# A four-direction scan network on one core: softplus keeps its exponential in SBUF, and the projection's wait changes

## The chip, the cores and the metric

The kernel runs on one core of a Trainium2 chip. The metric is the device time in microseconds of one execution of the whole program, from one launch. Engines are named as in the profile: PE is TensorE, DVE is VectorE, ACT is ScalarE, POOL is GpSimd, SP is SyncE, which issues most of the DMAs.

## The reference

Four images of 64x64 positions and 192 channels go through four layers. Layers 0 to 2 are selective scans in four directions; the fourth layer has no scan. Of a scan layer only this matters here: an inner width of 384 channels, a state of 16 numbers a channel, and for each of four directions a recurrence over 4096 positions, whose step size is a softplus:

```python
delta = softplus(delta + bias)           # one step size per channel and position
dA = exp(dt[..., None] * A)              # decay of each of the 16 states
h = dA * h + dt * B * u                  # the recurrence
y = einsum('bkdn,bkn->bkd', h, C)        # sum over the 16 states
```

All data are float32. softplus(z) is computed by the kernel as relu(z) + min(ln(1 + exp(-|z|)) + 2^-23, exp(-|z|)).

## The kernel before, in words

A hardware loop runs over the 4 images. For each it builds the four layers one after another: `norm_conv` (norm, input projection, depthwise convolution, projection to dt, B and C), then for layers 0 to 2 `scan` and `out_gated`, for layer 3 `out_proj`. All engines meet at a barrier between them.

`scan` is where the change lies. It goes through 4 passes k (directions; k = 0 and 2 by rows, called even, k = 1 and 3 by columns, called odd), in each through 8 chunks of 512 positions, and in each chunk through 3 channel blocks d of 128 channels. One (chunk, block) is called a unit here: 96 units in a scan, 12 scans in the program. A unit has 8 pairs g of state columns. For each pair:

- PE (`inputs`, L813) writes dt * u * B of both states of the pair into two of four PSUM banks;
- ACT (`make_decays`, L936) writes the decays exp(dt * a) of the two states into SBUF;
- DVE (`scans`, L1029) runs two scans of 512, which read a decay in SBUF and an input in PSUM and write a ring of four pairs in SBUF;
- ACT (`keep_last`, L925) keeps the last column, called carry;
- POOL (`weigh`, L1066) multiplies both results of the pair, 128x1024, by C; it waits for that carry;
- PE (`sums`, L827) transposes the products and sums them over the states into PSUM.

Beside this, in each unit, the dt of the next unit is made. Its steps stand at fixed places among the pairs, given by constants: PE's z matmul (`project_dt`, L788) at pair 1; ACT's relu and abs of z (`softplus_in`, L891 and L892) at pair 2; ACT's exp and ln (`softplus_log`, L897 and L900) at pair 3; DVE's minimum and addition (`make_dt`, L1005 and L1010) after the scans of pair 3; POOL's dt * u (`make_dtu`, L1056) after its product of pair 3; PE's transposes of that (L795) at pair 6. Also at pair 3, ACT copies the previous unit's sum (`keep_yT`, L945), and at pair 4, in the first block of a chunk, it issues two DMAs for the next chunk's B (`spread`, L240). Each engine goes through its own list strictly in order. `keep_last` of a pair stands in ACT's list two pairs later: that of pair 2 after `softplus_log` and `keep_yT`, that of pair 3 after the decays of pair 4 and `spread`.

The first dt of a scan (one unit in 96) is made in `norm_conv` (L447, L450, L530 to L535), which the change leaves alone.

z has one PSUM bank, `Z_BANK`. Before the change the exp is written back into it, the minimum too, and so the bank is in use from the z matmul to the addition. `sp_t` is a tile of three slots of 512 in SBUF: slot 0 takes relu(z), slot 1 |z|, slot 2 the ln. Two operations outside the scans are read for comparison: in `out_gated`, `sum_y` (L1251, L1253) adds on the DVE and `centre` (L1257) subtracts a mean in PSUM, while POOL adds squares (L1313, L1315); in `out_proj` the same are L1480 and L1483 on the DVE and L1532 and L1535 on POOL. In `norm_conv`, L477 is a convolution tap on the DVE. L1184 is an exp from SBUF to SBUF on ACT.

Of the kernel before, what the change touches and what calls it, by code (L numbers as in the profile page):

```python
# [21 lines left out]
ACT = mybir.ActivationFunctionType  # L22
# [30 lines left out]
LN_SLACK = 2.0 ** -23  # L53
# [15 lines left out]
def wait(eng, sem, value):  # L69

    if not (isinstance(value, int) and value <= 0):
        eng.wait_ge(sem, value)


def build(nc, x_in, ident_in, group_in, ones_in, w_in, w_out, w_xp, w_dt, vecs, out):
# [3 lines left out]
    with ctx:  # L79
# [33 lines left out]
        dt = regB[:, o:o + 2 * T].rearrange("p (q t) -> p q t", q=2); o += 2 * T  # L113
# [3 lines left out]
        sp_t = regB[:, o:o + 3 * T].rearrange("p (s t) -> p s t", s=3); o += 3 * T  # L117
# [28 lines left out]
        ps = ctx.enter_context(nc.psum_tensor("ps", [P, 8, T], F32))  # L146
# [104 lines left out]
        def wait_even(eng):  # L251

            for q in range(2):
                eng.wait_ge(even_stored[q], NCH // 2 * EVEN)
# [418 lines left out]
        def scan(l, b):  # L673
# [6 lines left out]
            Y_BANK, Z_BANK, T_BANK = 4, 6, 7  # L680
            LAST = chunk_of(K - 1, NCH - 1, NCH // 2 - 1)

            def chunks(eng, step):


                for k in range(K):
                    before = chunk_of(k - 1, NCH - 1, NCH // 2 - 1) if k else None
                    after = chunk_of(k + 1, 0, 0) if k + 1 < K else None
                    c = [chunk_of(k, n, n // 2) for n in range(NCH)]
                    for n in range(NCH):  # L690
                        step(c[n], c[n - 1] if n else before, c[n + 1] if n + 1 < NCH else after, n % 2)
# [7 lines left out]
            def following(this, after, d):  # L699

                return (this, d + 1) if d + 1 < NDB else after and (after, 0)
# [7 lines left out]
            def unit(c, d):  # L709
                return c[3] * NDB + d  # L710

            def half(c, d, g):
                return (c[3] * NDB + d) * PAIRS + g

            def par_of(c, par, this, d):

                return (par + (c is not this) + d) % 2

            with nc.Block(no_gpsimd_drain=True) as block:
# [59 lines left out]
                def _(pe):  # L779
                    def project_dt(c, d):  # L780
                        k, n, _, S = c

                        wait(pe, dt_made, unit(c, d))
                        if d == 0:
                            if k > 1:
                                pe.wait_ge(dw_loaded, (k - 1) * 16)
                            pe.wait_ge(dts_loaded, (S + 1) * 16)
                        nc.tensor.matmul(ps[:, Z_BANK, :], dt_w[0:R + 1, k % 2, d * P:(d + 1) * P],  # L788
                                         dts[0:R + 1], start=True, stop=True).then_inc(z_mm, 1)
# [71 lines left out]
                    def step(this, before, after, par):  # L861
                        k, n, _, S = this
                        for d in range(NDB):
                            nxt = following(this, after, d)
                            for g in range(PAIRS):
                                inputs(this, d, g, (par + d) % 2, par)
                                if nxt and g == PE_Z:
                                    project_dt(*nxt)
                                if (old := behind(this, before, d, g, PE_LAG)):
                                    sums(*old, par_of(old[0], par, this, old[1]))  # L870
                                if g == PE_SKIP and (old := behind(this, before, d, 0, PAIRS)):
                                    start_y(old[0], old[1], par_of(old[0], par, this, old[1]))
                                if g == PE_Y and (old := behind(this, before, d, 0, PAIRS)):
                                    turn_y(old[0], old[1], par_of(old[0], par, this, old[1]))
                                if nxt and g == PE_TR:
                                    pe.wait_ge(dtT_made, unit(this, d) + 1)
                                    turn_dtu(*nxt)
# [7 lines left out]
                def _(act):  # L885
# [8 lines left out]
                    def softplus_log(c, d):  # L894
                        U = unit(c, d)
                        act.wait_ge(sp_abs, 2 * U + 2)
                        nc.scalar.activation(ps[:, Z_BANK, :], sp_t[:, 1], ACT.Exp,  # L897
                                             scale=-1.0).then_inc(sp_exp, 1)
                        act.wait_ge(sp_exp, U + 1)
                        nc.scalar.activation(sp_t[:, 2], ps[:, Z_BANK, :], ACT.Ln,  # L900
                                             bias=1.0).then_inc(sp_ln, 1)

                    def keep_turned(c, d, up):
# [96 lines left out]
                @block.vector  # L1000
                def _(dve):
                    def make_dt(c, d, up):
                        U = unit(c, d)
                        dve.wait_ge(sp_ln, U + 1)
                        nc.vector.scalar_tensor_tensor(ps[:, Z_BANK, :], sp_t[:, 2], LN_SLACK, ps[:, Z_BANK, :],  # L1005
                                                       ALU.add, ALU.min).then_inc(sp_half, 1)
                        dve.wait_ge(sp_half, U + 1)

                        wait(dve, a_made, 2 * PAIRS * (U - 1))
                        nc.vector.tensor_tensor(dt[:, up, :], ps[:, Z_BANK, :], sp_t[:, 0],  # L1010
                                                ALU.add).then_inc(dt_made, 1)

                    def scans(c, d, g):
                        k, n, _, S = c
                        J = half(c, d, g)
                        b = ps[:, 2 * (g % 2):2 * (g % 2) + 2, :].rearrange("p i (t s) -> p s (i t)", s=2)
                        dve.wait_ge(b_made, J + 1)

                        wait(dve, yT_mm, J - RING + 1)
                        if J == 1:  # L1020
                            wait_even(dve)
                        begun = isinstance(n, int) and n == 0
                        if not begun:
                            dve.wait_ge(carried, J - NDB * PAIRS + 1)
                        for s in range(2):
                            dve.wait_ge(a_made, 2 * J + s + 1)
                            way = slice(None) if k < 2 else slice(None, None, -1)
                            at = 2 * g + s
                            nc.vector.tensor_tensor_scan(  # L1029
                                ring[:, g % RING, s, way], decays[:, g % 2, s, way], b[:, s, way],  # L1030
                                0.0 if begun else carry[:, d, at:at + 1], ALU.mult, ALU.add).then_inc(scanned, 1)

                    def step(this, before, after, par):
                        for d in range(NDB):
                            nxt = following(this, after, d)
                            for g in range(PAIRS):
                                scans(this, d, g)
                                if nxt and g == DVE_DT:  # L1040
                                    make_dt(*nxt, par_of(nxt[0], par, this, nxt[1]))
                    chunks(dve, step)
# [579 lines left out]
```

## Time and profile before

| | |
|---|---|
| median of 3 runs | 27,995.89 us (27,990.83 to 27,998.6) |
| the profiled execution | 27,997.93 us, span 27,996.2 us |
| PE busy | 26,574.5 us, 95% of the span |
| DVE busy | 25,757.7 us, 92% |
| POOL busy | 23,396.5 us, 84% |
| ACT busy | 19,561.3 us, 70% |
| granted clock of PE, mean | 0.981 |
| PE's clock in the 40 slices of the span | 9 tenths or more in all |

The page of a profile has the busy time of each engine, the groups of instructions by line with their mean duration and the idle time of the engine just before them, and what ended that idle time. A record's duration runs from where the engine takes the instruction up to its end; it holds time in which the instruction stands on the engine and can't go on. Records of one engine that follow each other overlap by up to 0.1 us. The timeline merges equal instructions that follow one another and gives their count; the first number is the start in the span. POOL's durations are rough. A wait's releaser is inferred.

### The profile page before, as it was taken

Reading aid. Unit: us, or ns where it says so; the run is one execution under the profiler, and the core shown is the slowest. Engines: PE = TensorE matmul, PEld = TensorE weight load, DVE = VectorE, ACT = ScalarE, POOL = GpSimd, SP = SyncE. Lnnn points to the kernel's source line nnn. Section 1 sums busy time; section 2 is a strip of 40 time slices with the busy share of each in tenths; the row PEclk is TensorE's granted clock in tenths of the full one; section 3 lists DMA queues with packets and bytes.
Section 4 is the critical chain, followed back from the end, with each engine's and each line's share of the span. In section 5 each row is a group of like instructions: output and inputs, shape, how many; then the busy total and the mean of one; then the engine's idle time right before and its main releaser. Section 6 shows DMA issues by size and latency. Waiting matters only on the chain. (4 is left out here: it accounts for less than half of the span.)

```text
span 27996.2 us, 601988 instructions
## 1 busy us (share of the span) xinstructions
PE 26574.5 (95%) x242880; PEld 20088.3 (72%) x242880; DVE 25757.7 (92%) x24430; ACT 19561.3 (70%) x38408; POOL 23396.5 (84%) x10688
## 2 busy tenths in 40 slices
PE   9999999998999999999899999999989999999998
PEld 6776775775677677578567767757756776775774
DVE  8998998997899899899789989989978998998997
ACT  6776775775677677577567767757756776775775
POOL 7996995994799699599479969959947996995994
PEclk9999999999999999999999999999999999999999
DMA  3332332331333233233133323323313332332331
GB/s 108 105 102 83 108 106 83 108 110 45 105 106 103 82 108 107 83 108 111 46 104 106 103 83 105 107 85 108 110 44 105 104 105 83 105 107 85 108 110 46
DMA packets 3555690, 2679.60 MB, mean 96 GB/s; under 512 B 3255540, under 2 KB 3258828, under 8 KB 3294776
## 3 DMA queue, kind: packets, MB, share of 16 engines
q1 hardware_dynamic: 493560, 2628.56, 26.4%
q10 hardware_dynamic: 3059328, 12.24, 6.1%
q8 instruction: 1934, 31.69, 0.5%
q14 instruction: 868, 7.11, 0.1%
HBM read 2541.99 MB, written 111.15 MB: 95 GB/s over the span
## 5 line engine op out<-in xcount | busy, mean ns | idle before, releaser
L1066 POOL TENSOR_TENSOR regB<-regB,regA 128x1024 f32<-128x1024 f32 x9216 | 21500.3, 2381 | 552.5 <-ACT carry L925 540.9
L1029 DVE TENSOR_TENSOR_SCAN regB<-regB,carry,ps 128x512 f32<-128x512 f32 x16128 | 19038.5, 1256 | 90.9 <-PE ps L813 82.3
L936 ACT ACTIVATE regB<-regB,a_neg 128x512 f32<-128x512 f32 x18432 | 12176.0, 708 | 1.2 <-issue 0.2
L813 PE MATMUL ps<-regA,regB 64*128 64x128 f32 x147456 | 10742.5, 285 | 99.2 <-DVE regB L1029 56.7
L813 PEld LDWEIGHTS ps<-regA,regB 64*128 64x128 f32 x147456 | 9006.0, 188 | 2390.9 <-issue 2139.8
L827 PE MATMUL ps<-ident,regB 128*128 128x128 f32 x73728 | 10068.8, 280 | 345.1 <-POOL regB L1066 206.8
L827 PEld LDWEIGHTS ps<-ident,regB 128*128 128x128 f32 x73728 | 7938.8, 141 | 2215.2 <-issue 775.4
L925 ACT ACTIVATE carry<-regB 128x2 f32<-128x2 f32 x9216 | 1886.0, 205 | 5506.4 <-DVE regB L1029 4956.7
L1029 DVE TENSOR_TENSOR_SCAN regB<-regB,ps 128x512 f32<-128x512 f32 x2304 | 2603.8, 1198 | 391.9 <-PE ps L813 354.4
L1056 POOL TENSOR_TENSOR regB<-regB,u 128x512 f32<-128x512 f32 x1140 | 1620.4, 1421 | 0.0
L396 POOL TENSOR_TENSOR regB<-regB,u 128x512 f32<-128x512 f32 x12 | 15.2, 1267 | 1675.2 <-DVE regB L450 1675.2
L788 PE MATMUL ps<-regB,dt_w 13*128 13x512 f32 (+1 forms) x2280 | 1288.0, 645 | 0.0
L477 DVE SCALAR_TENSOR_TENSOR regB<-pad,vec,regB 128x512 f32<-128x512 f32 x1728 | 1152.7, 743 | 0.0
L960 ACT ACTIVATE pad<-ps 128x512 f32<-128x512 f32 x1152 | 947.6, 823 | 30.3 <-PE ps L854 30.3
L795 PE MATMUL ps<-ident,regB 128*128 128x128 f32 x4608 | 703.7, 276 | 188.4 <-SPq L743 174.3
L1532 POOL TENSOR_TENSOR regB<-regB 128x512 f32<-128x512 f32 x32 | 44.6, 1395 | 959.3 <-ACT regB L1434 959.3
L1010 DVE TENSOR_TENSOR regB<-ps,regB 128x512 f32<-128x512 f32 x1140 | 788.6, 692 | 39.1
L1005 DVE SCALAR_TENSOR_TENSOR ps<-regB,ps 128x512 f32<-128x512 f32 x1140 | 766.9, 673 | 0.0
L595 PE MATMUL ps<-regA,regB 96*128 96x512 f32 x1536 | 724.0, 625 | 37.6 <-ACT regA L488 37.6
L623 PE MATMUL ps<-u,regB 128*88 128x512 f32 (+1 forms) x1536 | 697.0, 608 | 40.2 <-ACT u L502 40.2
L945 ACT ACTIVATE regB<-ps 128x512 f32<-128x512 f32 x1152 | 681.6, 592 | 46.2 <-PE ps L827 46.2
L900 ACT ACTIVATE regB<-ps 128x512 f32<-128x512 f32 x1140 | 682.3, 598 | 36.2
(117 smaller groups left out, 14527.8 us busy)
## 6 DMA issues: line engine op xcount, KB each, us to landing
regA<-c SPq DMA_DIRECT2D x1536, 1024.0 KB, 4.7
regA<-eye SPq DMA_DIRECT2D x384, 2048.0 KB, 7.7
regA<-x_in SPq DMA_DIRECT2D x16, 1536.0 KB, 11.5
x_keep<-regA SPq DMA_DIRECT2D x16, 1536.0 KB, 12.5
regA<-x_keep SPq DMA_DIRECT2D x16, 1536.0 KB, 11.3
regB<-xd SPq DMA_DIRECT2D x128, 192.0 KB
xd<-regB SPq DMA_DIRECT2D x64, 192.0 KB
x_out<-regA SPq DMA_DIRECT2D x8, 1536.0 KB
```

The lines of the kernel that those rows point to most:

```text
L477: nc.vector.scalar_tensor_tensor(dst, src, wt, part, ALU.mult, ALU.add).then_inc(cv_step, 1)
L788: nc.tensor.matmul(ps[:, Z_BANK, :], dt_w[0:R + 1, k % 2, d * P:(d + 1) * P], dts[0:R + 1], start=True, stop=True).then_inc(z_mm, 1)
L813: mm = nc.tensor.matmul(b.rearrange("p (t s) -> p s t", s=2), dtuT[at, up, q, :], diag[at, cp, q, g], start=True, stop=True)
L827: mm = nc.tensor.matmul(ps[:, Y_BANK + up, at], ring[:, g % RING, s, at], ident[:], start=g == 0 and s == 0 and q == 0, stop=g == PAIRS - ...
L925: nc.scalar.activation(carry[:, d, 2 * g:2 * g + 2], ring[:, g % RING, :, T - 1 if c[0] < 2 else 0], ACT.Copy).then_inc(carried, 1)
L936: nc.scalar.activation(decays[:, g % 2, s], dt[:, up, :], ACT.Exp, scale=a_neg[:, c[0], d, 2 * g + s:2 * g + s + 1]).then_inc(a_made, 1)
L960: nc.scalar.activation(in_order(y_acc, k, d, n), as_chunk(ps[:, Y_BANK + up, :], k), ACT.Copy).then_inc(y_kept, 1)
L1005: nc.vector.scalar_tensor_tensor(ps[:, Z_BANK, :], sp_t[:, 2], LN_SLACK, ps[:, Z_BANK, :], ALU.add, ALU.min).then_inc(sp_half, 1)
L1010: nc.vector.tensor_tensor(dt[:, up, :], ps[:, Z_BANK, :], sp_t[:, 0], ALU.add).then_inc(dt_made, 1)
L1029: nc.vector.tensor_tensor_scan(ring[:, g % RING, s, way], decays[:, g % 2, s, way], b[:, s, way], 0.0 if begun else carry[:, d, at:at + 1] ...
L1056: nc.gpsimd.tensor_tensor(dtu.rearrange("p (q i r) -> p i q r", i=ROWS, q=QS), dt[:, up, :].rearrange("p (i q r) -> p i q r", i=ROWS, q=QS ...
L1066: nc.gpsimd.tensor_tensor(ring[:, g % RING], ring[:, g % RING], c_all[:, g], ALU.mult).then_inc(g_made, 1)
```

## The change

Three places. The exponential is written to slot 1 of `sp_t`, over |z|, and the ln reads it there. The minimum on the DVE reads slots 2 and 1 of `sp_t` and writes slot 2; the addition reads slots 2 and 0. So from relu and abs on, the bank of z holds nothing that is needed, and z's matmul for unit U waits for the 2 U reads of the units before (`sp_abs`) where it waited for their dt (`dt_made`). The position of every instruction on every engine is as before.

```diff
--- before.py
+++ after.py
@@ -780,7 +780,7 @@
                     def project_dt(c, d):
                         k, n, _, S = c
 
-                        wait(pe, dt_made, unit(c, d))
+                        wait(pe, sp_abs, 2 * unit(c, d))
                         if d == 0:
                             if k > 1:
                                 pe.wait_ge(dw_loaded, (k - 1) * 16)
@@ -894,10 +894,10 @@
                     def softplus_log(c, d):
                         U = unit(c, d)
                         act.wait_ge(sp_abs, 2 * U + 2)
-                        nc.scalar.activation(ps[:, Z_BANK, :], sp_t[:, 1], ACT.Exp,
+                        nc.scalar.activation(sp_t[:, 1], sp_t[:, 1], ACT.Exp,
                                              scale=-1.0).then_inc(sp_exp, 1)
                         act.wait_ge(sp_exp, U + 1)
-                        nc.scalar.activation(sp_t[:, 2], ps[:, Z_BANK, :], ACT.Ln,
+                        nc.scalar.activation(sp_t[:, 2], sp_t[:, 1], ACT.Ln,
                                              bias=1.0).then_inc(sp_ln, 1)
 
                     def keep_turned(c, d, up):
@@ -1002,12 +1002,12 @@
                     def make_dt(c, d, up):
                         U = unit(c, d)
                         dve.wait_ge(sp_ln, U + 1)
-                        nc.vector.scalar_tensor_tensor(ps[:, Z_BANK, :], sp_t[:, 2], LN_SLACK, ps[:, Z_BANK, :],
+                        nc.vector.scalar_tensor_tensor(sp_t[:, 2], sp_t[:, 2], LN_SLACK, sp_t[:, 1],
                                                        ALU.add, ALU.min).then_inc(sp_half, 1)
                         dve.wait_ge(sp_half, U + 1)
 
                         wait(dve, a_made, 2 * PAIRS * (U - 1))
-                        nc.vector.tensor_tensor(dt[:, up, :], ps[:, Z_BANK, :], sp_t[:, 0],
+                        nc.vector.tensor_tensor(dt[:, up, :], sp_t[:, 2], sp_t[:, 0],
                                                 ALU.add).then_inc(dt_made, 1)
 
                     def scans(c, d, g):
```

## Rows read from the trace of the kernel before

**Rows 1.** The page: busy times, and the groups of the scan layers
```profile
PE 26574.5 (95%) x242880; PEld 20088.3 (72%) x242880; DVE 25757.7 (92%) x24430; ACT 19561.3 (70%) x38408; POOL 23396.5 (84%) x10688
...
L1066 POOL TENSOR_TENSOR regB<-regB,regA 128x1024 f32<-128x1024 f32 x9216 | 21500.3, 2381 | 552.5 <-ACT carry L925 540.9
L1029 DVE TENSOR_TENSOR_SCAN regB<-regB,carry,ps 128x512 f32<-128x512 f32 x16128 | 19038.5, 1256 | 90.9 <-PE ps L813 82.3
...
L1005 DVE SCALAR_TENSOR_TENSOR ps<-regB,ps 128x512 f32<-128x512 f32 x1140 | 766.9, 673 | 0.0
```

**Rows 2.** Timeline, an odd pass: start us, us, engine, line, operation, out<-in, count [idle]
```profile
1002.93 0.58 ACT L897 ACTIVATE ps<-regB 128x512 f32<-128x512 f32 x1
1004.52 0.21 ACT L925 ACTIVATE carry<-regB 128x2 f32<-128x2 f32 x1
...
1006.17 0.68 DVE L1005 SCALAR_TENSOR_TENSOR ps<-regB,ps 128x512 f32<-128x512 f32 x1
1006.88 0.69 DVE L1010 TENSOR_TENSOR regB<-ps,regB 128x512 f32<-128x512 f32 x1
...
1007.28 0.20 ACT L925 ACTIVATE carry<-regB 128x2 f32<-128x2 f32 x1 [1.34 <-issue]
...
1007.48 18.91 DVE L1029 TENSOR_TENSOR_SCAN regB<-regB,carry,ps 128x512 f32<-128x512 f32 x16
...
1009.95 1.55 POOL L1056 TENSOR_TENSOR regB<-regB,u 128x512 f32<-128x512 f32 x1
1011.46 18.63 POOL L1066 TENSOR_TENSOR regB<-regB,regA 128x1024 f32<-128x1024 f32 x8
...
1018.32 1.12 PE L788 MATMUL ps<-regB,dt_w 13*128 13x512 f32 x2
```

**Rows 3.** Timeline, two stretches of an even pass
```profile
340.93 0.20 ACT L925 ACTIVATE carry<-regB 128x2 f32<-128x2 f32 x1 [1.43 <-issue]
341.28 2.36 POOL L1066 TENSOR_TENSOR regB<-regB,regA 128x1024 f32<-128x1024 f32 x1 [0.49 <-ACT carry L925]
...
440.53 0.67 DVE L1005 SCALAR_TENSOR_TENSOR ps<-regB,ps 128x512 f32<-128x512 f32 x1
440.64 0.21 ACT L925 ACTIVATE carry<-regB 128x2 f32<-128x2 f32 x1 [0.34 <-DVE regB L1029]
...
443.96 1.27 POOL L1056 TENSOR_TENSOR regB<-regB,u 128x512 f32<-128x512 f32 x1
```

**Rows 4.** Single lines by form: busy us, mean ns | idle us before it
```profile
L477 DVE SCALAR_TENSOR_TENSOR regB<-pad,vec,regB 128x512 f32<-128x512 f32 x1728 | 1152.7, 743 | 0.0
...
L477 DVE SCALAR_TENSOR_TENSOR regB<-pad,vec,ps 128x512 f32<-128x512 f32 x288 | 204.9, 741 | 273.9 <-PE ps L607 273.5
...
L1184 ACT ACTIVATE regB<-regB 128x512 f32<-128x512 f32 x96 | 60.5, 630 | 3.1
```

**Rows 5.** Lines beside POOL's work: duration ns min/median/max
```profile
L1257 DVE TENSOR_TENSOR pad<-pad,ps x96: 1753/1754/1755, 2107.9 to 27626.5; 128x1536 f32<-128x1536 f32 x96
...
L1253 DVE TENSOR_TENSOR regA<-regA,pad x96: 691/692/1653, 2096.6 to 27615.2; 128x512 f32<-128x512 f32 x96
...
L1315 POOL TENSOR_TENSOR regB<-regB x96: 1262/1279/1828, 2112.6 to 27631.5; 128x512 f32<-128x512 f32 x96
...
L1029 DVE TENSOR_TENSOR_SCAN regB<-regB,carry,ps x16128: 1243/1255/1282, 207.6 to 27562.8; 128x512 f32<-128x512 f32 x200
```

**Rows 6.** Timeline, DVE and POOL in two layers' output stages
```profile
2112.62 1.83 POOL L1315 TENSOR_TENSOR regB<-regB 128x512 f32<-128x512 f32 x1
2113.35 1.65 DVE L1253 TENSOR_TENSOR regA<-regA,pad 128x512 f32<-128x512 f32 x1
...
6909.92 1.64 DVE L1483 TENSOR_TENSOR regA<-regA,pad 128x512 f32<-128x512 f32 x1
...
6911.09 1.59 POOL L1535 TENSOR_TENSOR regB<-regB 128x512 f32<-128x512 f32 x1
```

**Rows 7.** The table of waits: us in total, times, longest us
```profile
ACT carry L925 <- issue: 541.6, 276, 7.0
```

## The prediction

> **What bounds the kernel now.** I read the page first, then the timeline of the three scan layers, then the rows of single lines. The page's shares (PE 95%, DVE 92%, POOL 84%) do not separate the engines [rows 1]. Of its costliest groups the DVE's scans (L1029) and POOL's products (L1066) belong to the scan layers, where the work repeats in units: one unit is one chunk and one channel block, with 8 pairs of state columns. In a unit the DVE runs 16 scans and, after the fourth pair (pair 3, counting from 0), the two operations of dt for the unit that follows (L1005, L1010); POOL runs 8 products and, after product 3, one dt*u (L1056).
>
> Two stretches of timeline give the period. In an odd pass [rows 2] the DVE has no gap: 1.31 us for dt (1006.17 to 1007.48), then 16 scans in 18.91, of which the last 0.07 overlaps the next operation: 20.15 us. POOL has no gap either: L1056 to the next start 1.51 (1009.95 to 1011.46), eight L1066 18.6, together 20.1. In an even pass L1056 takes 1.27 [rows 3], so POOL's own work is 19.8 and the DVE alone sets the pace. The DVE has no slack at all, POOL 0 to 0.3 us a unit. Whatever lengthens the DVE's turn in a unit lengthens the unit.
>
> The edited operations stand 1140 times each [rows 1]: 12 scans (3 layers, 4 images) of 95, the first dt of each being made elsewhere. In 31 units of each scan, 372 in all, ACT also issues two DMAs for the next chunk (`spread`) between pair 2's work and carry 3; 768 have none.
>
> **The change part by part.**
>
> *z's matmul (L788) waits for the two reads of its bank instead of the previous dt.* Nothing: the reads stand ahead of the exp of 1002.93 on ACT, dt ends at 1007.57, and the next z matmul runs at 1018.32 [rows 2]. Either condition is met over 10 us before it, and its place in PE's queue is unchanged; a dt that comes 3 us later would not reach it under the old wait either.
>
> *ACT's exp and ln in SBUF.* The exp (L897) takes 0.58 us [rows 2]; the nearest exp from SBUF to SBUF, L1184, takes 630 ns [rows 4]. I take 0.05 us for each of the two. The DVE doesn't see it: its min starts at 1006.17, and the ln must be done before carry 2 at 1004.52, which stands behind it on ACT. But carry 2 (L925) itself is late, 0.7 us after its scan (pair 2 is done 2.35 us before 1006.17, at 1003.82), since the exp, the ln and the copy of yT stand in front of it. It comes 0.1 us later now, and POOL's product 2 waits for it, which matters below.
>
> *The DVE's min and add, SBUF only.* As bare durations this is nothing: L477 exists with a PSUM operand and without, 741 and 743 ns [rows 4]; the add L1253, all SBUF, is 692 at the median [rows 5], and L1010 is 0.69 now [rows 2]. The largest reading is 743 for L1005's 673 [rows 1], 70 ns x 1140 = 80 us; I take 0 and keep the 80 for the range.
>
> The cost lies in who else reads SBUF. Today every DVE operation inside a scan layer has one tensor in SBUF and one in PSUM. After the edit the min and the add have two tensors in SBUF, and POOL, whose product also reads two, is always busy. Where this case has that pairing, both engines stop in turns [rows 5, 6]. L1253 (two SBUF tensors) ranges from 691 to 1653 ns beside POOL's L1315, which goes from 1262 to 1828; L1257, with a PSUM tensor, in the same stretches stays within 1753 to 1755, and the scans, with one SBUF tensor, within 1243 to 1282 under a POOL that hardly rests. The timeline shows the form [rows 6]: L1253 starts at 2113.35 and ends at 2115.00, 0.55 after POOL's L1315 at 2114.45; it has stood until the product was through. Then POOL: L1535 starts at 6911.09, while L1483 (waiting since 6909.92) runs until 6911.56; it ends 1.12 later, its own 1.26 less 0.14. The one that comes second waits for the whole of the other, and POOL, queued during the first DVE operation, gets in before the second. The Trainium skill, SBUF — State Buffer, section Who interferes with whom, has this rule: an operation of the DVE with two SBUF inputs and one of GpSimd exclude each other for the whole instruction. The trace agrees, with the 0.55 and 1.12 just read; without the rule the sum would be 0 to 80 us, with it what follows.
>
> The walk for a unit, with 0 where the DVE is ready for the min (pair 3 scanned). After the change POOL has slack and no backlog: it starts a product 0.35 after its carry (340.93, 341.28) [rows 3].
> - Product 2: carry 2 leaves 1.65 before 0 (1004.52, 1006.17), 0.1 later now; the product ends at -1.55 + 0.35 + 2.37 = 1.17.
> - The min stands until then, and ends at 1.17 + 0.55 = 1.72.
> - Product 3: carry 3 leaves at 0.11 (440.53, 440.64) [rows 3], so it is queued from 0.46 and goes in before the add, which is ready at 1.75. It ends 1.12 + 1.10 after the min (the 1.10 is 2.37 less 1.27): 3.94.
> - The add ends at 4.49, and the next scan begins 0.09 before that (1007.48 against 1007.57): 4.40. Now it is 1.31. **The unit grows by 3.09 us.**
> - In the 372 units with DMA issues carry 3 is held by them: at 1007.28 it leaves 1.11 after the min's start, 1.34 of idle "issue" before it [rows 2]. Product 3 is then ready at 1.46, just before the add's 1.75. But the table of waits has 276 such idles of 1.96 us on average [rows 7], 0.62 more, and that makes 2.08, behind the add. Where the add comes first, it ends at 2.44, the scan starts at 2.35, and the unit grows by 1.04. I take half and half: 2.07.
>
> Sum: 768 x 3.09 + 372 x 2.07 = 2373 + 768 = 3141 us. Cover for POOL: its unit becomes 20.1 + about 0.5 behind the min + 0.55 for dt, 21.2 of 23.2 us, so the DVE remains the bound and POOL waits about 2 us a unit for carries. PE and ACT only gain slack. Against the profiled execution (27,997.9 us, span 27,996.2) this gives 31,139; the median of the runs is 2 us below the profiled one, so I say **31,140**.
>
> Ends: the lower one has carry 2 leaving on time (0.11 after its scan at -2.35, so product 2 ends at 0.48) and the add first in all 372: 768 x 2.40 + 372 x 0.35 = 1973 us, 29,970. The upper one has POOL first everywhere, 1140 x 3.09 = 3523, and the 80 us of duration: 31,600.
>
> **The rivals.**
> *One stop only.* The add always follows the min before POOL gets in. Each unit grows by 1.04: 1186 us, 29,184. For it: POOL's sequencer may need time after a lock. Against it: at 6911.09 POOL did get in, with its next product ready in time [rows 6]. Chance 0.07.
> *No stop at all, no change.* POOL's 128x1024 product might leave gaps for the DVE, or the new operands turn out not to meet it. Then ends are 0 and +80 us, 27,998 to 28,078. Against: two engines without gaps, and every meeting in the timeline of rows 6 costs. Chance 0.06, 0.05 of it within 0.2%.
> *Faster.* If PSUM were what makes the pair slow, the dependent pair of 1.31 us could come down to two pitches of 0.61 (1006.88 to 1007.48), 0.09 us x 1140 = 103 us, 27,895. It decides if L1005's record falls and its neighbours on POOL don't touch it, and in full only where POOL's 20.1 doesn't bind. Against: 741 and 743 for L477. The Trainium skill, VectorE: DVE Perf Modes, section on the TRN2 errata, gives a fixed 120 cycles from PSUM and 58 from SBUF; by it an estimate is 65 ns for each operation, about 147 us faster in all; L477's pair of rows disagrees. Chance 0.02.
>
> **How the numbers follow.** The forecast with its ends has 0.85. The range is its own, 29,970 to 31,600; what lies outside is 0.15. Faster or slower counts from 0.2% (56 us), about what a measurement of this kernel can tell from no change: faster 0.02, same 0.05, slower 0.93 (0.85 + 0.07 + 0.01).
>
> **What would show it.** L1005's mean should rise from 673 ns to about 1.7 us and L1010's from 0.69 to some 2.4 us, with 0.69 where the add comes first and 2.74 where POOL does; some L1066 should read 2.7 instead of 2.37; the DVE's unit should be 23.2 us, and POOL's idle before L1066 for ACT's carry should rise from 541 to some 2,000 us. L1029 should keep 1256 ns and L788 should wait for nothing. If L1010 stays at 0.69 while L1005 is long, it is the second way; if both stay, the third. A POOL that waits less than 0.5 us a unit would say that it, not the DVE, sets the unit, and my walk is wrong.

## The result, and the profile after

| | before | changed |
|---|---|---|
| median | 27,997.2 us (27,985.0 to 28,002.9, 6 runs) | 31,493.7 us (31,477.3 to 31,515.5, 6 runs) |
| span of the profiled execution | 27,996.2 us | 31,475.5 us |
| granted clock of PE, mean | 0.981 | 0.934 |

The ratio is 1.125, with a 95% interval from 1.1237 to 1.1263. The forecast was 31,140 in a range from 29,970 to 31,600: the time is in the range, 354 us above the forecast. The loss is 3,496 us, where the sum gave 3,141.

The page of the changed kernel, the same groups as in [rows 1] (busy us, mean ns | idle us before it, releaser):

```profile
PE 27862.7 (89%) x242880; PEld 21340.2 (68%) x242880; DVE 28473.6 (90%) x24430; ACT 19641.3 (62%) x38408; POOL 23988.2 (76%) x10688
...
L1066 POOL TENSOR_TENSOR regB<-regB,regA 128x1024 f32<-128x1024 f32 x9216 | 22022.7, 2411 | 2890.7 <-ACT carry L925 2856.5
L1029 DVE TENSOR_TENSOR_SCAN regB<-regB,carry,ps 128x512 f32<-128x512 f32 x16128 | 19150.6, 1256 | 807.3 <-PE ps L813 779.4
...
L1029 DVE TENSOR_TENSOR_SCAN regB<-regB,ps 128x512 f32<-128x512 f32 x2304 | 2608.6, 1197 | 444.9 <-PE ps L813 430.3
L1010 DVE TENSOR_TENSOR regB<-regB 128x512 f32<-128x512 f32 x1140 | 2315.4, 2031 | 39.2
...
L1005 DVE SCALAR_TENSOR_TENSOR regB<-regB 128x512 f32<-128x512 f32 x1140 | 1835.7, 1610 | 0.0
```

The min (L1005) went from 673 to 1610 ns, the add (L1010) from 0.69 to 2031 ns. A scan still takes 1256 ns. But the DVE now also stands idle before its scans, waiting for PE's L813: 807.3 and 444.9 us, where it was 90.9 [rows 1] and, for the first chunks, 391.9. Here are the DVE's own terms in us, of which it had no slack to absorb any:

| | before | changed | difference |
|---|---|---|---|
| L1005, min | 766.9 | 1835.7 | +1068.8 |
| L1010, add | 788.6 | 2315.4 | +1526.8 |
| idle before the scans, both forms | 482.8 | 1252.2 | +769.4 |
| the scans' own records, both forms | 21,642.3 | 21,759.2 | +116.9 |
| sum | | | +3481.9 |

The spans differ by 3479.3 us, so nothing else is missing. (The last term is read as overlap: a scan that starts after a wait no longer overlaps the one before it by up to 0.1 us, and the DVE waits for L813 1432 times now, 339 before.)

The row of the add (duration ns min/median/max), and who waited for it (us, times):

```profile
L1010 DVE TENSOR_TENSOR regB<-regB x1140: 691/2727/2915, 158.3 to 31011.2; 128x512 f32<-128x512 f32 x190
...
  POOL regB L1056: 549.8, 807
```

L1005 in the same view has 1146/1387/4726. The add has two forms, 0.69 and 2.73 us; counted one by one in the trace, 747 are long and 393 short. The short ones are of two kinds:

- 333 of them stand in the 372 units that issue the next chunk's DMAs, where carry 3 comes late. In all 372 of these units the rule is the same: where product 3 starts after the add has started the add is short, where it starts before, long.
- The other 60, all in block 1, follow a min that took 4 us or more, because it stood through product 2 and product 3. Such a unit has both stops, in one operation, and costs 3.6 us.

So POOL's dt*u stands idle for dt in 747 + 60 = 807 units. One of the 60, with POOL's eight products, which end at 874.37 (start us, us, engine, line, operation, count [idle]):

```profile
855.73 18.64 POOL L1066 TENSOR_TENSOR regB<-regB,regA 128x1024 f32<-128x1024 f32 x8
...
870.73 4.19 DVE L1005 SCALAR_TENSOR_TENSOR regB<-regB 128x512 f32<-128x512 f32 x1
874.95 0.69 DVE L1010 TENSOR_TENSOR regB<-regB 128x512 f32<-128x512 f32 x1
```

The timeline of an odd pass shows both forms of the add, against [rows 2]:

```profile
1129.55 1.30 DVE L1005 SCALAR_TENSOR_TENSOR regB<-regB 128x512 f32<-128x512 f32 x1
1130.89 0.69 DVE L1010 TENSOR_TENSOR regB<-regB 128x512 f32<-128x512 f32 x1
...
1130.93 2.87 POOL L1066 TENSOR_TENSOR regB<-regB,regA 128x1024 f32<-128x1024 f32 x1 [0.62 <-ACT carry L925]
...
1135.25 19.08 POOL L1066 TENSOR_TENSOR regB<-regB,regA 128x1024 f32<-128x1024 f32 x8
...
1150.26 1.86 DVE L1005 SCALAR_TENSOR_TENSOR regB<-regB 128x512 f32<-128x512 f32 x1
1152.15 2.73 DVE L1010 TENSOR_TENSOR regB<-regB 128x512 f32<-128x512 f32 x1
1154.81 7.12 DVE L1029 TENSOR_TENSOR_SCAN regB<-regB,carry,ps 128x512 f32<-128x512 f32 x6
...
1154.96 1.52 POOL L1056 TENSOR_TENSOR regB<-regB,u 128x512 f32<-128x512 f32 x1 [0.63 <-DVE regB L1010]
```

In the first unit, one that issues the next chunk's DMAs, product 3 is ready at 1130.93, and the add took its turn at 1130.89: it ends after 0.69, and the product stands 0.5 us longer (2.87). In the second the min waits some 1.3 us behind product 2 and goes next, although product 3's record follows that of product 2 without a gap (eight products take 19.08, not 18.6: product 3 stands 0.5 for the min). Then product 3 goes, and the add at 1152.15 stands for it: 2.73 us. POOL's dt*u starts 0.08 after it.

What the forecast did not have is behind the stop. PE, in an even pass:

```profile
3106.35 0.60 PE L854 MATMUL ps<-ident,regB 128*128 128x128 f32 x4
3110.00 2.08 PE L813 MATMUL ps<-regA,regB 64*128 64x128 f32 x16 [3.05 <-DVE regB L1029]
3112.01 1.97 PE L827 MATMUL ps<-ident,regB 128*128 128x128 f32 x8
...
3114.76 1.80 PE L813 MATMUL ps<-regA,regB 64*128 64x128 f32 x16
3116.49 1.10 PE L827 MATMUL ps<-ident,regB 128*128 128x128 f32 x8
3117.52 1.16 PE L813 MATMUL ps<-regA,regB 64*128 64x128 f32 x16
```

```profile
3104.85 2.73 DVE L1010 TENSOR_TENSOR regB<-regB 128x512 f32<-128x512 f32 x1
...
3107.50 7.12 DVE L1029 TENSOR_TENSOR_SCAN regB<-regB,carry,ps 128x512 f32<-128x512 f32 x6
...
3116.61 7.13 DVE L1029 TENSOR_TENSOR_SCAN regB<-regB,carry,ps 128x512 f32<-128x512 f32 x6 [1.99 <-PE ps L813]
```

PE's next inputs (L813) belong to pair 6 and need pair 4 scanned, so PE has nothing to do for 3.05 us. Then the same 16 matmuls take 2.08 us, not 1.16, and the 8 transposes 1.97, not 1.09. The work for pair 7 ends at 3116.56, and the DVE, which has had pairs 4 to 6, has waited 1.99 us for it. The windows of this stretch say why. Each line has its length, the busy us and count of PE, PEld (the weight loads), DVE, ACT and POOL, then the granted clock, and the DMA's share and GB/s:

```profile
3106.00:3107.00 1.00, 0.95 (x9) 0.71 (x7) 1.00 (x1) 0.00 (x0) 1.00 (x1) 1.00 0.00 0
...
3109.00:3110.00 1.00, 0.00 (x1) 0.00 (x1) 1.00 (x2) 0.02 (x1) 0.00 (x0) 0.66 0.00 0
3110.00:3111.00 1.00, 1.00 (x8) 1.00 (x10) 1.00 (x1) 1.00 (x3) 0.74 (x1) 0.50 0.00 0
...
3115.00:3116.00 1.00, 1.00 (x12) 1.00 (x14) 0.00 (x0) 1.00 (x3) 0.37 (x1) 0.50 0.00 0
3116.00:3117.00 1.00, 1.00 (x13) 0.88 (x12) 0.39 (x1) 0.78 (x2) 1.00 (x1) 0.93 0.00 0
3117.00:3118.00 1.00, 1.00 (x14) 0.83 (x14) 1.00 (x2) 0.00 (x0) 1.00 (x1) 1.00 0.00 0
```

The granted clock falls from 1.00 to 0.50 (2.4 to 1.2 GHz) at the end of the idle time and is back at 1.00 six to seven us later. The Trainium skill, TensorE: Matmul & The Clock Gate, Part 1, says that the array's clock has two levels and that idleness brings the lower one; these rows agree. Before the change PE's idle time (PEld counted in) before L813 for the scans was 295 us in 1375 pieces, against 5,097 in 2819 now, and every stretch of 280 us inside the first scan was granted 1.00. Two lines of the table of waits after the change (us, times, longest) show both sides, PE waiting for scans and scans waiting for PE:

```profile
PE ps L813 <- DVE regB L1029: 2538.6, 1148, 3.7
...
DVE regB L1029 <- PE ps L813: 1209.8, 1432, 30.8
```

### The profile page after: what moved, and what is told of

Its sections match the earlier page's. It is cut to its first block and busy times, and to the rows that moved or that the text cites. A ratio compares the mean times of both kernels' runs of the same rounds, so it can differ in the third digit from the quotient of the medians.

```text
span 31475.5 us, 601988 instructions
## 1 busy us (share of the span) xinstructions
PE 27862.7 (89%) x242880; PEld 21340.2 (68%) x242880; DVE 28473.6 (90%) x24430; ACT 19641.3 (62%) x38408; POOL 23988.2 (76%) x10688
## 5 line engine op out<-in xcount | busy, mean ns | idle before, releaser
L1066 POOL TENSOR_TENSOR regB<-regB,regA 128x1024 f32<-128x1024 f32 x9216 | 22022.7, 2411 | 2890.7 <-ACT carry L925 2856.5
L1029 DVE TENSOR_TENSOR_SCAN regB<-regB,carry,ps 128x512 f32<-128x512 f32 x16128 | 19150.6, 1256 | 807.3 <-PE ps L813 779.4
L813 PE MATMUL ps<-regA,regB 64*128 64x128 f32 x147456 | 11352.1, 296 | 2555.9 <-DVE regB L1029 2538.6
L813 PEld LDWEIGHTS ps<-regA,regB 64*128 64x128 f32 x147456 | 9541.3, 198 | 4931.2 <-DVE regB L1029 2557.8
L827 PE MATMUL ps<-ident,regB 128*128 128x128 f32 x73728 | 10658.5, 290 | 88.9 <-POOL regB L1066 67.0
L827 PEld LDWEIGHTS ps<-ident,regB 128*128 128x128 f32 x73728 | 8439.4, 147 | 1926.9 <-issue 545.8
L1029 DVE TENSOR_TENSOR_SCAN regB<-regB,ps 128x512 f32<-128x512 f32 x2304 | 2608.6, 1197 | 444.9 <-PE ps L813 430.3
L1010 DVE TENSOR_TENSOR regB<-regB 128x512 f32<-128x512 f32 x1140 | 2315.4, 2031 | 39.2
L1005 DVE SCALAR_TENSOR_TENSOR regB<-regB 128x512 f32<-128x512 f32 x1140 | 1835.7, 1610 | 0.0
L788 PE MATMUL ps<-regB,dt_w 13*128 13x512 f32 (+1 forms) x2280 | 1284.8, 644 | 0.0
L795 PE MATMUL ps<-ident,regB 128*128 128x128 f32 x4608 | 914.6, 334 | 175.9 <-SPq L743 173.1
L908 ACT ACTIVATE regB<-ps 128x512 f32<-128x512 f32 x1152 | 679.0, 589 | 398.2 <-PE ps L795 396.3
L795 PEld LDWEIGHTS ps<-ident,regB 128*128 128x128 f32 x4608 | 747.9, 180 | 190.0 <-SPq L743 183.3
L900 ACT ACTIVATE regB<-regB 128x512 f32<-128x512 f32 x1140 | 720.5, 632 | 36.2
## 6 DMA issues: line engine op xcount, KB each, us to landing
x_keep<-regA SPq DMA_DIRECT2D x16, 1536.0 KB, 12.5
```

The lines of the kernel that those rows point to most:

```text
L795: mm = nc.tensor.transpose(ps[:, T_BANK, q * P:(q + 1) * P], dtu[:, q * P:(q + 1) * P], ident[:])
L813: mm = nc.tensor.matmul(b.rearrange("p (t s) -> p s t", s=2), dtuT[at, up, q, :], diag[at, cp, q, g], start=True, stop=True)
L827: mm = nc.tensor.matmul(ps[:, Y_BANK + up, at], ring[:, g % RING, s, at], ident[:], start=g == 0 and s == 0 and q == 0, stop=g == PAIRS - ...
L1005: nc.vector.scalar_tensor_tensor(sp_t[:, 2], sp_t[:, 2], LN_SLACK, sp_t[:, 1], ALU.add, ALU.min).then_inc(sp_half, 1)
L1010: nc.vector.tensor_tensor(dt[:, up, :], sp_t[:, 2], sp_t[:, 0], ALU.add).then_inc(dt_made, 1)
L1029: nc.vector.tensor_tensor_scan(ring[:, g % RING, s, way], decays[:, g % 2, s, way], b[:, s, way], 0.0 if begun else carry[:, d, at:at + 1] ...
```

## The experiments

All are compared with the kernel before on the same chip, where that kernel took 28,050 to 28,071 us, some 50 to 70 us more than in the result above; so the ratios count, and small distances from an expected time do not. "Clock" is PE's mean granted clock.

**1. One SBUF operand for each operation.** The exp stays in SBUF, the ln goes to z's bank, z's matmul waits for dt:

```diff
-nc.scalar.activation(sp_t[:, 2], sp_t[:, 1], ACT.Ln,
+nc.scalar.activation(ps[:, Z_BANK, :], sp_t[:, 1], ACT.Ln,
-nc.vector.scalar_tensor_tensor(sp_t[:, 2], sp_t[:, 2], LN_SLACK, sp_t[:, 1],
+nc.vector.scalar_tensor_tensor(ps[:, Z_BANK, :], ps[:, Z_BANK, :], LN_SLACK, sp_t[:, 1],
-nc.vector.tensor_tensor(dt[:, up, :], sp_t[:, 2], sp_t[:, 0],
+nc.vector.tensor_tensor(dt[:, up, :], ps[:, Z_BANK, :], sp_t[:, 0],
```

> The exp stands in SBUF as in the change, but the ln goes to z's PSUM bank, so the min and the add each read one tensor in SBUF and one in PSUM; z's matmul waits for dt as before. Theory (two SBUF inputs and POOL's product exclude each other): no cost, 27,998 within 60 us, L1005 0.67 and L1010 0.69 us. Rival (SBUF as the place of the exp costs by itself, through ACT or the DVE's reads): a good part of the 3,496 us stays, over 29,000.

Measured: ratio 0.9999 (0.9989 to 1.0009). From the page:

```profile
L1010 DVE TENSOR_TENSOR regB<-ps,regB 128x512 f32<-128x512 f32 x1140 | 788.8, 692 | 39.2
L1005 DVE SCALAR_TENSOR_TENSOR ps<-ps,regB 128x512 f32<-128x512 f32 x1140 | 770.2, 676 | 0.0
```

SBUF as a place costs nothing: the exp stands there, and the min reads one operand from it. What costs is the second SBUF operand.

**2. The old wait in the changed kernel.**

```diff
-wait(pe, sp_abs, 2 * unit(c, d))
+wait(pe, dt_made, unit(c, d))
```

> The changed kernel with the old wait of z's matmul (on the previous dt). Theory: the wait never decides, 31,494 within 60 us, and PE's idle before L813 as in the change. Rival (the new wait lets z's matmul or what follows run at a worse moment): back towards 27,998, by more than 200 us.

Measured: ratio 1.1238 (1.1219 to 1.1257), and the DVE's idle time for PE 1,239 us against 1,210. That is the changed kernel's ratio: the wait does nothing.

**3. Only the min with two SBUF operands** (and the old wait; the min writes to z's bank, the add reads it there):

```diff
-nc.vector.scalar_tensor_tensor(sp_t[:, 2], sp_t[:, 2], LN_SLACK, sp_t[:, 1],
+nc.vector.scalar_tensor_tensor(ps[:, Z_BANK, :], sp_t[:, 2], LN_SLACK, sp_t[:, 1],
-nc.vector.tensor_tensor(dt[:, up, :], sp_t[:, 2], sp_t[:, 0],
+nc.vector.tensor_tensor(dt[:, up, :], ps[:, Z_BANK, :], sp_t[:, 0],
```

> Only the min has two SBUF inputs; it writes to PSUM and the add reads it there; old wait. Theory: the min stands until POOL's product 2 is through (L1005 1.2 to 1.9 us), the add follows at once (L1010 0.69); growth 0.7 to 1.0 us a unit, 28,800 to 29,150, granted clock 0.97 or more since PE idles under 2 us. Rival (each SBUF operation costs a fixed share): 29,750, half of the 3,496.

Measured: 29,103 us, ratio 1.0373 (1.0356 to 1.039), clock 0.979, in the range expected.

```profile
L1005 DVE SCALAR_TENSOR_TENSOR ps<-regB 128x512 f32<-128x512 f32 x1140 | 1989.6, 1745 | 0.0
...
L1010 DVE TENSOR_TENSOR regB<-ps,regB 128x512 f32<-128x512 f32 x1140 | 788.3, 691 | 39.2
```

The min stands for product 2, 1745 ns on average, and the add, with its PSUM operand, is never touched: it runs beside product 3. The growth is the min's: 1,223 us, less 96 of idle time before the scans and 36 of their own records, makes 1,091, where the span is 1,080 longer than the one of the table above.

**4. Only the add with two SBUF operands** (exp in PSUM, as before the change):

```diff
-nc.vector.scalar_tensor_tensor(ps[:, Z_BANK, :], sp_t[:, 2], LN_SLACK, ps[:, Z_BANK, :],
+nc.vector.scalar_tensor_tensor(sp_t[:, 2], sp_t[:, 2], LN_SLACK, ps[:, Z_BANK, :],
-nc.vector.tensor_tensor(dt[:, up, :], ps[:, Z_BANK, :], sp_t[:, 0],
+nc.vector.tensor_tensor(dt[:, up, :], sp_t[:, 2], sp_t[:, 0],
```

> Only the add has two SBUF inputs: exp in PSUM as before, the min reads it there and writes to SBUF. Theory: the add comes while product 2 still runs and takes its turn before product 3; L1010 about 1.2 to 1.7 us, growth 0.4 to 0.8 us a unit, 28,450 to 28,900; min_two and add_two together cost about 1,500 us, far less than the change's 3,496, because the long stop (behind product 3) and PE's clock need both operations. Rival (fixed shares): the two costs add up to 3,496.

Measured: 28,967 us, ratio 1.0319 (1.0302 to 1.0336), clock 0.972, just above the range expected. The add takes 1447 ns on average, as expected, with a median of 1151; but its longest is 4036, and 119 of the 1140 take over 3.0 us, which was not expected. The timeline has one of these, with POOL's products around it:

```profile
1111.48 18.61 POOL L1066 TENSOR_TENSOR regB<-regB,regA 128x1024 f32<-128x1024 f32 x8
...
1126.32 0.67 DVE L1005 SCALAR_TENSOR_TENSOR regB<-regB,ps 128x512 f32<-128x512 f32 x1
1127.02 3.62 DVE L1010 TENSOR_TENSOR regB<-regB 128x512 f32<-128x512 f32 x1
```

The add was ready at 1127.02, while product 2 ran. Eight products stand in 1111.48 to 1130.09 without a gap, the last being product 3, which began about 1127.75. The add did not get in between them: it stood for both, and the eight took 18.61, undisturbed. I had expected it to take its turn there, as the min at 1150.26 in the changed kernel does. What decides between the two was not tried. Experiments 3 and 4 together cost 6.9%, some 1,944 us, more than the 1,500 expected, and the change 12.5%: the shares do not add up to it. Two reasons can be read: behind a stopped min, product 3 is ready before the add in most units, and the add stands for the whole of it (2031 ns on average in the change, 1447 here); and the granted clock, 0.979 and 0.972 in experiments 3 and 4, is 0.934 only where both operations stop.

**5. POOL held until dt is there.** In the changed kernel, ahead of product 3:

```diff
+if nxt and g == POOL_DTU:
+    pool.wait_ge(dt_made, unit(*nxt) + 1)
 weigh(this, d, g)
```

> The change, with POOL waiting for dt before its product 3, so that nothing of POOL's stands between min and add. Theory: L1010 falls from 2.03 us on average to 0.69 everywhere, L1005 stays 1.2 to 1.9, PE idles less than 2 us at a time and its granted clock returns to about 0.98: 28,800 to 29,300. Rival (the cost does not come from POOL's product going in between): POOL only loses time by the new wait, 31,500 or more.

Measured: 29,373 us, ratio 1.0473 (1.0456 to 1.0491), clock 0.981, just above the range expected.

```profile
L1005 DVE SCALAR_TENSOR_TENSOR regB<-regB 128x512 f32<-128x512 f32 x1140 | 2236.2, 1962 | 0.0
...
L1010 DVE TENSOR_TENSOR regB<-regB 128x512 f32<-128x512 f32 x1140 | 789.0, 692 | 39.2
```

The added wait saves 7.8% of the time of the kernel before. The add is short in all 1140 units, so the product that goes in between was its whole stop. The min stands longer than expected, 1962 ns. The likely reason is that POOL, which starts product 3 later, still runs late at the next min: it waits for carries only 102 times (433 us), where it did 2926 times in the change. PE idles for less, at most 2.5 us before L813, and the DVE's idle time for L813 is 362 us, below what it was before the change (437).

**6. Half a product.** POOL's product on 128x512 only:

```diff
-nc.gpsimd.tensor_tensor(ring[:, g % RING], ring[:, g % RING], c_all[:, g],
+nc.gpsimd.tensor_tensor(ring[:, g % RING, 0], ring[:, g % RING, 0], c_all[:, g, 0],
```

> The change, with POOL's product cut from 128x1024 to the first state's 128x512 (the second state is not weighted by C). Theory (the add stands for the whole of the product in between): L1010's long form falls from 2.73 by half a product (1.1) to about 1.6 us, L1005 towards 0.7; 28,700 to 29,300. Rival (a fixed penalty for an operation with two SBUF inputs beside a busy POOL): L1010 keeps its 2.7.

Measured (one execution): 28,507 us, clock 0.982.

```profile
1105.57 0.67 DVE L1005 SCALAR_TENSOR_TENSOR regB<-regB 128x512 f32<-128x512 f32 x1
1105.97 1.40 POOL L1066 TENSOR_TENSOR regB<-regB,regA 128x512 f32<-128x512 f32 x1 [0.41 <-ACT carry L925]
1106.28 1.65 DVE L1010 TENSOR_TENSOR regB<-regB 128x512 f32<-128x512 f32 x1
```

The add's long form falls from 2.73 to 1.65 us, by 1.08, with a product that is 1.1 us shorter (1.28 for 2.37). That is no fixed penalty: the add stands for as long as POOL's instruction lasts. The min is 671 ns on average, since a short product 2 is through before it comes; that was expected. The time is below the range for two other reasons: only 768 adds are long, those of the 372 units that issue DMAs being short, and the idle time before the scans is 308 us, 174 less than before the change.

**7. PE kept busy in the stop.** In the changed kernel, two matmuls of 128x512 into z's bank, which is free then, in blocks 1 and 2 of a chunk:

```diff
+if nxt and g == PE_Y and d > 0:
+    pe.wait_ge(sp_abs, 2 * unit(*nxt) + 2)
+    for _ in range(2):
+        nc.tensor.matmul(ps[:, Z_BANK, :], ident[:], u[:, 0, 0:T], start=True, stop=True)
```

> The change, and in blocks 1 and 2 of each chunk PE runs two matmuls of 128x512 (about 2.05 us) into z's free bank after turn_y, in the idle time behind the DVE's stop; they change no result. Theory (part of the cost is PE's clock, which falls in that idle time): granted clock from 0.934 to 0.97 or more, the DVE's idle for L813 from 1,210 to about 450 us, 30,750 (30,500 to 31,000), with L1005 and L1010 as in the change. Rival (the DVE waits for PE because of the order of the work, not the clock): more work on PE gains nothing, 31,450 or slower.

Measured: 31,174 us, ratio 1.1112 (1.1094 to 1.1131), clock 0.968: work added, and faster than the change by 1.4% of the kernel before, where 2.7% was expected; the time is above the range. The scans are L1033 here, and each matmul added has two records (so x4 for the two). The timeline, first a unit with the two matmuls (L878), then one of block 0 without:

```profile
1111.64 1.88 PE L878 MATMUL ps<-u,ident 128*128 128x512 f32 x4
1112.36 18.84 DVE L1033 TENSOR_TENSOR_SCAN regB<-regB,carry,ps 128x512 f32<-128x512 f32 x16
...
1114.85 1.16 PE L813 MATMUL ps<-regA,regB 64*128 64x128 f32 x16 [1.33 <-DVE regB L1033]
...
1138.06 2.08 PE L813 MATMUL ps<-regA,regB 64*128 64x128 f32 x16 [3.10 <-DVE regB L1033]
...
1144.82 5.97 DVE L1033 TENSOR_TENSOR_SCAN regB<-regB,carry,ps 128x512 f32<-128x512 f32 x5 [2.19 <-PE ps L813]
```

With them PE idles 1.33 us, the inputs take 1.16, and the DVE runs 16 scans in one piece (18.84). Without them, in the same kernel, PE idles 3.10, the inputs take 2.08, and the DVE waits 2.19. The gain is less than expected, since the units in which the DVE no longer waits for PE lose more to POOL's products: 920 adds are long, where 747 were in the change, the min takes 1691 ns on average for 1610, and both together 4,597 us for 4,151.

**8. The same in all three blocks.**

```diff
-if nxt and g == PE_Y and d > 0:
+if nxt and g == PE_Y:
```

> As warm2, with the two matmuls in all three blocks of a chunk. In warm2 the block-0 units still lose the clock where their add stands long. Theory (PE's clock): granted clock 0.975 or more, the DVE's idle for L813 from 593 to about 450 us; but where POOL's product comes late in block 0, 2 us more on PE can delay it, so only 0 to 200 us faster than warm2: 30,950 to 31,200. Rival (extra work on PE, whatever the clock): slower than warm2.

Measured: 30,910 us, ratio 1.1011 (1.0993 to 1.1029), clock 0.983, just below the range, a little more gain than expected. The groups of this kernel (the min is L1009, the add L1014):

```profile
L1033 DVE TENSOR_TENSOR_SCAN regB<-regB,carry,ps 128x512 f32<-128x512 f32 x16128 | 19011.3, 1251 | 37.8 <-PE ps L813 36.6 <-ACT regB L940 0.3
L1014 DVE TENSOR_TENSOR regB<-regB 128x512 f32<-128x512 f32 x1140 | 2652.0, 2326 | 39.2
...
L1009 DVE SCALAR_TENSOR_TENSOR regB<-regB 128x512 f32<-128x512 f32 x1140 | 1967.7, 1726 | 0.0
```

The idle time before the scans is 364.5 us, less than before the change (482.8). PE has more to do here and is late less often, so it was its clock that made that term. Min and add take 4,620 us, 3,064 more than before: this is the kernel that the forecast had worked out, in which the stop costs what POOL makes it cost and PE's clock adds nothing. Summed over the trace's units, the 372 that issue DMAs lose 734 us, where the forecast had 768, and the others 2,330, where it had 2,373.

**9. One matmul in all blocks.**

> One matmul (1.02 us) in all three blocks: PE's idle time behind the stop falls from about 3.0 to 2.0 us. Theory: if two us of idle do not cost the clock, as pool_held showed by its 0.981, this keeps it as well, 30,950 to 31,250. If one matmul is too little, the time lies at 31,400 to 31,500 with the granted clock near 0.94.

Measured (one execution): 31,227 us, clock 0.960. The time is at the upper end of the theory's range, but the clock lies between the two cases, and so does the idle time before the scans, 765 us. Two units of its timeline:

```profile
1106.21 1.16 PE L813 MATMUL ps<-regA,regB 64*128 64x128 f32 x16 [2.16 <-DVE regB L1033]
...
1150.55 1.16 PE L813 MATMUL ps<-regA,regB 64*128 64x128 f32 x16 [2.38 <-DVE regB L1033]
```

In these two the inputs keep their 1.16 us behind the idle time. In others the clock must be lost, since its mean is lower; one matmul is not always enough.

Experiments 7 to 9 took nothing from POOL's stop. **Held and busy**, pool_held with one matmul in blocks 1 and 2:

> As pool_held, with one such matmul in blocks 1 and 2. Theory: there the clock is not lost, so one more matmul gains nothing: equal to pool_held within 100 us or slower. If it gains over 100 us, PE's clock costs there too.

Measured (one execution): 29,370 us against 29,373, clock 0.981. Where the clock is not lost, the matmul gains nothing, and costs nothing.

## Why the prediction was right, and where it was short

*The mechanism* held. Two operations with two SBUF tensors each and POOL's product now exclude each other: shown by experiment 1 (take the second SBUF tensor away, keep SBUF: no cost), by 5 (hold POOL's product: the add is free) and by 6 (halve the product: the stop is 1.08 shorter). The rule of the Trainium skill (SBUF — State Buffer, Who interferes with whom) agrees, with 2.73 against 1.65 us.

*z's wait and the exp in SBUF cost nothing*, as forecast: experiments 2 and 1. L897 is 614 ns and L900 632, 35 and 34 more; I had taken 50 each.

*The walk of a unit.* The add's long form was to be 2.74, and is 2.73. The min was to end at 1.72; its mean is 1.61, its median 1.39. Min and add together cost 2,596 us, where 3,141 was worked out, 545 too much. The trace's units say where. The term that was mis-sized is "In the 372 units ... I take half and half": 333 of the 372 adds are short there, not 186, and these units lose 341 us, where the sum had 768. The other 768 units lose 2,254 us (2.93 each), where it had 2,373 (3.09 each).

Both follow from the next item, as far as the units show. Where the DVE has waited for PE, ACT's carry 2 and POOL's product 2 come earlier by the min's clock, and the min waits less. In block 1, its median is 1.84 us in the units whose last 16 scans had no idle time before them and 1.39 where they had 0.5 to 1.5 us. An earlier end of the min lets the add come before product 3: with PE kept busy (experiment 8), 197 of the 372 adds are short, near the half that was taken, and the two operations cost 3,064, within 3% of the sum.

*The step that failed* is "PE and ACT only gain slack". It set PE's cost at nothing without asking what the idle time does to PE. PE loses its clock in the very time that it is given: 769 us of idle time and 117 of lost overlap before the scans, 886 us that the sum did not have. Experiment 8 takes them away by keeping PE busy. The two errors pull in opposite directions, 545 us too much in the stop and 886 too little for PE, and so the total is only 10% short of the measured growth. That the total came so near is in part luck.

*The rivals.* One stop only: the 333 units do behave like it, and pool_held, experiment 5, is that case made for all units; it lies at 4.7%, against the 4.2% that the rival's 29,184 would be. No stop, and faster: nothing of either. The Trainium skill (VectorE: DVE Perf Modes, the TRN2 errata) has 62 cycles more for an operand from PSUM, and the estimate from that was 65 ns for each operation. The runs do not agree: where nothing stops it, the add takes 692 ns with one tensor in PSUM (before) and 692 with both in SBUF (experiment 5), and the min 673 (before) and 671 with all in SBUF (experiment 6).

*The signs named ahead.* L1029 kept 1256 and L788 waits for nothing (1.7 us in all). POOL's idle time for the carry was to be some 2,000 us and is 2,857; in experiment 8, without PE's late units, it is 2,285.

## What to carry to other kernels

Moving an operand from PSUM to SBUF can be free in duration and dear in company: before doing it on the DVE, count the SBUF tensors of the instruction, and if it becomes two, look at how long POOL's instructions beside it are. Two such operations with a dependency between them cost more here (12.5%, and 10.1% with PE's clock kept) than the two alone added up (6.9%), because the other engine's next instruction gets in between. And when a change stops one engine for some us, look at what TensorE does in that time: if it idles, its next matmuls may run at half the clock, and that can be late for the engine that has just been freed.

## What the runs showed that was not expected

- PE's granted clock fell to 0.50 after 3.05 us without work, in the middle of a kernel that had been busy throughout, and about 2 us of matmuls without use, in the idle time, made the kernel faster: ratio 1.125 to 1.1011.
- An operation of the DVE that waits for POOL is not always the next. In the changed kernel the min gets in behind product 2 in most units, as at 1150.26, but in 60 of 1140 it stands through product 3 as well, and in experiment 4 the add does so in over 100. In the changed kernel all 60 are units in which carry 3 left before product 2 ended, but so did it in many units where the min got in. What decides is open.
- The short pauses of POOL decide: where product 3 was ready 0.04 us after the add's start (1130.93 against 1130.89), the unit was spared the 2.04 us between the two forms of the add. Of the 372 such units 333 were spared them.
